# Squares and LayerNorm row work moved within a block of a fused attention and FFN kernel

**Profile.** How to read it: one execution, slowest core, us unless ns; L and a number is a source line. 1 busy time by engine, 2 the same in 40 slices (tenths; PEclk the granted TensorE clock), 3 DMA queues, 4 the chain that set the end, 5 groups by cost and what they waited for, 6 DMA issues and landing times.

```text
span 2045.0 us, 31812 instructions; the slowest of 8 cores (2031.8 to 2045.0 us)
## 1 busy us (share of the span) xinstructions
PE 1647.6 (81%) x11968; PEld 1128.9 (55%) x12000; DVE 528.7 (26%) x1183; ACT 436.2 (21%) x905; POOL 153.2 (7%) x282
## 2 busy tenths in 40 slices
PE   0001799999995898898988989889898898988968
PEld 0000244444442485676856768567685676866757
DVE  0001533333322413323133231332313313133120
ACT  0000222223331123121231212312123121231211
POOL 1000000000000201011010110101101011010110
PEclk9999899999997798898988989899898898988979
DMA  9998112211002233515235152351533614335133
GB/s 151 162 119 103 42 42 42 42 42 42 21 21 63 94 104 114 186 59 190 104 114 194 57 184 104 114 197 55 182 104 113 216 56 163 104 113 186 44 143 125
DMA packets 90003, 220.22 MB, mean 108 GB/s; under 512 B 4592, under 2 KB 70128, under 8 KB 72192
## 3 DMA queue, kind: packets, MB, share of 16 engines
q1 hardware_dynamic: 78000, 184.59, 26.5%
q0 software_dynamic: 11856, 33.59, 11.8%
HBM read 226.58 MB, written 33.55 MB: 127 GB/s over the span
## 4 chain that ended last, share of the span: by engine, by line
PE 54%; DVE 6%; issue 3%; POOL 3%; DMA 1%; ACT 1%; DVEq 0%; POOLq 0%; ACTq 0%; SPq 0%
PE PB L665 22%; PE PB L690 21%; PE PB L605 4%; POOL tmp L616 3%; DVE ln L622 2%; PE PB L514 2%; PE PB L533 1%; PE PB L546 1%; PE PB L454 1%; PE PB L509 1%; DMA w2t<-w2bf 1%; PE PB L535 1%; DMA qb<-qsc 1%; DVE qz L560 0%; DVE msq L412 0%
## 5 line engine op out<-in xcount | busy, mean ns | idle before, releaser
L665 PE MATMUL PB<-ln,w_sb 128*128 128x256 bf16 x4096 | 460.6, 275 | 34.2 <-DVE ln L622 33.6
L690 PE MATMUL PB<-hT,w2t 128*128 128x256 bf16 x4096 | 450.5, 273 | 3.6 <-ACT hT L675 2.1
L665 PEld LDWEIGHTS PB<-ln,w_sb 128*128 128x128 bf16 x4096 | 371.2, 98 | 123.8 <-issue 39.7
L690 PEld LDWEIGHTS PB<-hT,w2t 128*128 128x128 bf16 x4096 | 399.1, 98 | 54.9 <-issue 8.8
L675 ACT ACTIVATE hT<-PB,b1c_sb 128x256 bf16<-128x256 f32 x512 | 242.4, 474 | 452.3 <-PE PB L665 451.7
L332 PE MATMUL PAkv<-wqkv_sb,lnx 128*128 128x512 bf16 x1008 | 223.1, 381 | 0.8
L616 POOL TENSOR_TENSOR tmp<-x,rbcB 128x256 f32<-128x256 f32 x128 | 92.6, 724 | 1145.2 <-DVE rbcB L583 1066.4
L234 PE MATMUL PAst<-xa,ones 128*1 128x512 bf16 x64 | 18.1, 435 | 193.4 <-DMA xa<-xT 193.4
L698 DVE SCALAR_TENSOR_TENSOR outb<-PB,b2c_sb,x 128x256 f32<-128x256 f32 x128 | 61.9, 484 | 415.9 <-PE PB L690 415.9
L332 PEld LDWEIGHTS PAkv<-wqkv_sb,lnx 128*128 128x128 bf16 x1024 | 100.0, 98 | 125.7 <-issue 7.5
L605 PE MATMUL PB<-attnT,wproj_sb 128*128 128x256 bf16 x1024 | 155.4, 321 | 10.7 <-DVE x L632 9.6
(11 more groups left out here) (91 smaller groups left out, 877.7 us busy)
## 6 DMA issues: line engine op xcount, KB each, us to landing
w2t<-w2bf SPq DMA_DIRECT2D x128, 1024.0 KB, 6.2
xb<-xT SPq DMA_DIRECT2D x16, 1024.0 KB, 9.9
outT<-outb SPq DMA_DIRECT2D x16, 1024.0 KB, 5.3
w_sb<-w POOLq DMA_DIRECT2D x1, 8192.0 KB, 94.5
w2bf<-w2r POOLq DMA_DIRECT2D x8, 1024.0 KB, 146.5
xa<-xT POOLq DMA_DIRECT2D x8, 1024.0 KB, 9.7
qsc<-qout SPq DMA_DIRECT2D x64, 128.0 KB, 1.9
qb<-qsc SPq DMA_DIRECT2D x16, 512.0 KB, 11.5
```

What stands on the lines that cost most here:

```text
L665: f1_mm = nc.tensor.matmul(PB[w % 2][:, 0:NB], w1_sb[:, c, w * 128:(w + 1) * 128], ln2[:, c, :], start=(c == 0), stop=(c == CK - 1))
L690: f2_mm = nc.tensor.matmul(PB[2 + d % 2][:, 0:NB], w2t[:, d % NW2BUF, w, :], hT[:, w, :], start=(w == 0), stop=(w == WK - 1))
```

**Old kernel.**

- time, median of 2 runs: 2050.46 us (2050.45 to 2050.47)
- profiled execution, its own time: 2046.35 us
- profiled execution, span of its slowest core (4): 2045.0 us
- spans of the 8 cores: 2031.8 to 2045.0 us
- mean granted TensorE clock: 0.923 to 0.926
- busy: TensorE matmul / VectorE / ScalarE / GpSimd: 81% / 26% / 21% / 7%
- chain that ended last: L665 / L690 / L605: 22% / 21% / 4% of the span

**Computes.**

```python
x = x + attn(layernorm(x))      # q, k through relu; z = 1 / (ksum . q + eps)
                                # out = ((v k^T) q) * z;  out @ w_proj.T + b_proj
x = x + ffn(layernorm(x))       # relu(x @ w1 + b1) @ w2 + b2
```

**Patch.** The row work on the statistics of block b-1 is issued at the head of iteration b, before the eight `qz` multiplications, and no longer between the second and the third of them. The squares of block b are issued ahead of the FFN of block b-1, and no longer after it. The statistics matmuls stay where they are, and no operation is added or left out.

```diff
@@ in the loop over b
+                if b >= 1:
+                    emit_rowpre2(b - 1)
                 if b < NBB:
                     if b == 0:
                         emit_zden(0)
...
                         s_qz.inc(nc.vector.tensor_tensor(
                             qz[:, c, :], qb[:, b % 2, c, :], PB[2 + c % 2][:, 0:NB], ALU.mult))
-                        if c == 1 and b >= 1:
-                            emit_rowpre2(b - 1)
                         if c == CK - 1 and b >= 1:
                             emit_negm2(b - 1)
                 if b == NBB:
-                    emit_rowpre2(b - 1)
                     emit_negm2(b - 1)
...
                 if b == 0:
                     emit_zden(1)
                     emit_zchain(1)
+                if b < NBB:
+                    emit_squaresB(b)
...
                 if b < NBB:
-                    emit_squaresB(b)
                     emit_statsB(b)
```

**After the run.** New time over old: 0.9773, so faster.

| | before | after |
|---|---|---|
| time, median of all timed runs | 2052.56 us | 2004.12 us |
| ratio of undisturbed runs, with its 95% interval | 1 | 0.9773 (0.9755 to 0.979) |
| profiled execution, its own time | 2046.35 us | 2005.22 us |
| spans of the 8 cores, and their mean | 2031.8 to 2045.0, 2037.9 us | 1991.0 to 2003.8, 1997.2 us |
| mean granted TensorE clock | 0.923 to 0.926 | 0.928 to 0.932 |

The medians and the ratio differ a little because some executions, slowed by a disturbance on one die, count in the medians alone. By the ratio the change takes 2.27% off, 46.5 us of 2050.

A forecast was written before the change was run, and what follows sets the result against it. The prediction took a relay between engines at each block's hand-over, not a busy engine, as the bound. 1.9 + 1.2 - 0.6 = 2.5 us a block, times 15, is 37 us: 2050 - 37 = 2013 us, range 1997 to 2028.

The forecast's parts named there:

- First term: Statistics matmuls in the hand-over: with squares made during the first FFN product, they end about 1.9 us earlier, 28 us over 15 blocks.
- Second term: Row work before the qz loop: most chunks run before TensorE's clock falls, up to 1.6 us a block, counted as 1.2.
- Third term: Projection after the broadcast: a broadcast 3 us earlier puts more of it at the lower clock, losing 0.6 us a block.
- The way to the other side: Row work first opens a 2 us TensorE gap; loop and projection run at lower clock, ending at 2052 us, no gain.

**Why the prediction was right, and where its sum was not.**

The forecast was 2013 us, in a range of 1997 to 2028, with a chance of 0.38 for faster by over 2%. The kernel took 2004 us, 0.9773 of the time before. The direction and the place were right: the hand-over, which is the stretch from the last FFN matmul of one block to the broadcast of the next block's LayerNorm rows, fell from 212.0 to 165.7 us over the 15 of them, and no other stage gave anything back that counts.

**The main cause is the squares.** Moved alone, they took the kernel to 0.982 of the time before, and the hand-overs from 212.0 to 176.9 us: 35.1 of the 46.3 us. Before, TensorE's eight matmuls on the squares were paced by VectorE, which began to square only after the last output eviction. With the squares made beside the FFN, the last statistics matmul starts 1.40 us behind the FFN and no longer 3.69.

**First term, the statistics done earlier because the squares are ready: forecast 1.9 us a block, measured 2.3.** The mechanism was right and the size low. The forecast lined the sixteen statistics matmuls up at 0.11 us each. In fact four of the eight on the squares start in the same instant as one on x1, which saves four steps more, 0.44 us. The two rows of sums lie in different column groups of the array (partition 0 and partition 32 of one bank). The Trainium skill's page "TensorEngine Tiling (Array Packing)", section "Key Properties", says that different tiles of the array can run matmuls in parallel; the trace agrees, with pairs at one start time.

**Second term, the order of the row work: forecast 1.2 us a block, measured 0.8** (3.1 us in all, less 2.3 for the squares). It was to come from the clock alone, by more of the qz loop running before the clock falls; "at the same clock I expect next to nothing". That step holds at the lower clock only. With the squares moved and the row work inside the loop, the median hand-over is 12.11 us; with the row work in front, it is 12.06 us in a block whose clock falls before the loop goes on. It goes down to 10.30 us where the clock falls late. At the full clock, held by extra matmuls, it is 10.23 us against 11.17. What the forecast overlooked is ScalarE's order: the logarithm, the exponential and the reset of the row work stand ahead of the first eviction of the attention (ScalarE's copy of a product out of its bank), and the third attention product waits for that eviction. At the full clock this product starts 4.99 us after the loop's first matmul with the row work inside the loop, and 4.03 us with it in front. At the lower clock TensorE needs about that long for its chunks anyway (4.97 us inside, 4.90 us in front), so the wait is hidden. The Trainium skill's page "TensorE: Matmul & The Clock Gate", section "Architectural detail: the array is 16× 32×32, not 1× 128×128", says that ScalarE's queue is strictly first in, first out; the trace of the kernel with the row work inside and the extra matmuls agrees, with the eviction at 1268.35 us right behind the reset at 1267.99, though the product that it copies had started at 1265.42.

So the order needs the full clock, and the clock more often stays up into the loop if the statistics in front of it are short: it had fallen before the loop went on in 33 of 112 blocks with the whole change, and in 77 with the row work moved alone. With the row work moved alone the hand-overs fell by 3.0 us; moved on top of the squares, it took off 11.2 us more (176.9 to 165.7). The whole time of the row work alone fell by 8 us, and some 2.5 us of that were not located.

**Third term, against it: forecast 0.6 us a block lost, measured 0.04** (205.0 to 205.5 us over 16 blocks, from the broadcast to the next FFN). This is the step of the sum that failed: the broadcast "would come 3 us earlier, so more of the projection runs at the lower clock". It took the end of the lower level (1.2 GHz) for fixed. The level ended earlier too, 17.0 us behind the FFN where it had been 19.9 (means of the 112 blocks). That is 5.7 us behind the broadcast where it had been 5.5, so the projection met hardly more of it. After the first broadcast of the run, the time spent at the level fell from 227 to 195 us, mean of the cores. What sets its end is not shown. Without this term, the forecast's own numbers give 1.9 + 1.2 = 3.1 us a block, 46 us, which is what was measured; that the two other errors cancel is luck.

**The way to the other side** was that a wait of 2 us for the row work makes the clock fall at once and costs all. Half of it came true: the wait is there (2.05 us), and in 37 of 112 blocks, where the hand-over is 12 us or more, nearly the whole loop ran at the lower clock. It cost those blocks only the second term: 12.06 us is still 2.35 us under the 14.41 us of before, about what the shorter statistics give (2.29 us). Eighteen matmuls in that wait, whose product nothing reads, took the kernel to 0.9696 of the time before, and the hand-over to 10.2 to 10.5 us in each of the 112 blocks.

In hindsight the chance of 0.38 was too low. With 0.44 us a block more for the paired statistics and no loss in the projection, the middle of the forecast would have stood beyond the line of 2%.

**What to carry to other kernels.**

In a stretch where engines hand short steps to one another, count each step from the end of the last dense stage, and move out whatever the next engine waits for that could have been made while its maker stood idle. Before moving row work about, look at every queue it passes through: here its last steps delayed another engine's evictions, and only at the full clock did that show. When two halves of a change act on one relay, time each alone, since one may be worth something only behind the other.

**What the runs showed of the hardware that was not expected.**

- Matmuls with one output row each, in two column groups of the array, started in pairs: four of the eight matmuls on the squares in each block of the changed kernel, and none before, when the squares arrived one by one.
- Eighteen matmuls a block whose product nothing reads made the kernel faster by 0.8% (0.9696 against 0.9773), because the granted clock fell 9.1 us behind the FFN in the median block and no longer at 5.3.
- The squares on VectorE and the casts on GpSimd, both reading x1, slow each other when they run side by side. The groups of the kernel before and then of the kernel after, in the second pass (line, operation, busy us, mean ns, idle before):

```profile
L496 POOL CAST xbf<-x 128x256 bf16<-128x256 f32 x120 | 42.1, 400 | 16.8 <-DVE x L632 16.7
L499 DVE TENSOR_TENSOR xsq<-x 128x256 bf16<-128x256 f32 x120 | 41.4, 418 | 0.0
```

```profile
L496 POOL CAST xbf<-x 128x256 bf16<-128x256 f32 x128 | 68.7, 581 | 51.2 <-DVE x L631 51.2
L499 DVE TENSOR_TENSOR xsq<-x 128x256 bf16<-128x256 f32 x128 | 65.2, 576 | 2.9 <-DVE x L631 2.9
```

A cast went from 400 to 581 ns and a square from 418 to 576, off the path. Eight casts alone, in a block of the kernel before:

```profile
1305.60 2.80 POOL L496 CAST xbf<-x 128x256 bf16<-128x256 f32 x8 [1.11 <-DVE x L632]
```

The Trainium skill's page "SBUF — State Buffer", section "Who interferes with whom", says that a VectorE instruction with two inputs in SBUF contends with a GpSimd instruction that reads SBUF, and calls the pair of ports that they share an exclusive lock. The contention is there. A lock held for whole instructions is not seen: eight of each took 4.17 and 4.40 us side by side, and one after the other they would take 2.76 + 2.80 = 5.56 us, an estimate from the times that they took apart. Both inputs of a square are the same tile here; whether that matters, no run shows.
